# An attention and expert kernel: the weighted values summed on POOL, TensorE's order changed, expert words loaded earlier

## The edit

Four things are done.
- POOL adds the second and third weighted value into the first, with two more operations a group, and TensorE transposes the sum alone: 4 transposes a group, not 12. `s_pv` now counts every operation, by `summed(g) = 3 * done(g)`; `prob` may be written again once the three products are read.
- In a TensorE step the queries go ahead of the attention, and the logits too go ahead of keys and values, except in the steps in which `late` is false.
- While t is below about 9 (`late` false), keys and values stand first of this part of the step on TensorE, and their eviction stands ahead of the attention's on ScalarE.
- The word of the next four blocks is loaded on TensorE after the up-products of the fourth block, and not ahead of those of the first.

```diff
+        def summed(g):
+            return W * done(g)
...
                     ins.then_inc(s_pv, 1)
+                    for j in range(1, W):
+                        pool.wait_ge(s_pv, summed(g) - W + j)
+                        pool.tensor_tensor(pv[:, 0], pv[:, 0], pv[:, j], ALU.add).then_inc(s_pv, 1)
...
-                wait(dve, s_pv, done(g - 1))
+                wait(dve, s_pv, summed(g - 1) - W + 1)
...
+                late = runs(t - 8, 1)
+                if runs(t - 1) and not late:
+                    keys(t, t - 1, (r - 1) % RING)
                 g, rg = t - 3, (r - 3) % RING
                 if runs(g):
                     act.wait_ge(s_atmm, done(g))
...
+                if runs(t - 1) and late:
+                    keys(t, t - 1, (r - 1) % RING)
...
+            def attention(t, g, rg):
+                pe.wait_ge(s_pv, summed(g))
+                wait(pe, s_at, done(g - 1))
+                for i in range(G):
+                    mm = pe.transpose(ps_t1[:, i], pv[:, 0, i], ident)
+                mm.then_inc(s_atmm, 1)
...
-                    pe.wait_ge(s_pv, done(g))
-                    wait(pe, s_at, done(g - 1))
-                    for i in range(G):
-                        for j in range(W):
-                            mm = turn(ps_t1[:, i], pv[:, j, i], i == 0 and j == 0, j == W - 1)
-                    mm.then_inc(s_atmm, 1)
...
+                late = runs(t - 8, 1)
+                if runs(t - 1) and not late:
+                    keys(t, t - 1, (r - 1) % RING)
+                if runs(t - 1):
+                    queries(t, t - 1, (r - 1) % RING)
+                if runs(t - 3):
+                    attention(t, t - 3, (r - 3) % RING)
+                if runs(t - 7, 1):
+                    logits(t, t - 7, (r - 7) % RING)
+                if runs(t - 1) and late:
+                    keys(t, t - 1, (r - 1) % RING)
+                if late:
+                    shared_out(t, t - 8)
...
-            words = {}
+            words = {0: word_of(pe, 0)}
...
-                if has(b) and (r == 0 or rb % BATCH == 0):
-                    words[rb // BATCH] = word_of(pe, (t - r) // BATCH - 1 if r == 0 else (t - r) // BATCH + rb // BATCH)
...
                     pe.matmul(ps_h[q][:, 2:4], xsT[:, q], up(eb), start=True, stop=True, skip_group_check=True).then_inc(s_hmm, 1)
+                    if rb % BATCH == BATCH - 1 and b + 1 < BLOCKS:
+                        words[b // BATCH + 1] = word_of(pe, b // BATCH + 1)
```

More of the change, by code:

```diff
@@ L897, in inverse_roots, with keys @@
                 act.activation(ln_rs[:, r % 2], ln_log[:], ACT.Exp, scale=-0.5).then_inc(s_rs, 1)
+            def keys(t, g, rg):
+                act.wait_ge(s_kvmm, done(g))
+                wait(act, s_pv, summed(g - 3))
+                at0 = 2 + G * rg
+                if isinstance(g, int) and g == 0:
+                    act.activation(kv[:, at0:at0 + 2], ps_kv[:, 0:2], ACT.Identity, scale=mask_l)
+                    act.activation(kv[:, at0 + 2:at0 + 4], ps_kv[:, 2:4], ACT.Identity).then_inc(s_kv, 1)
+                elif isinstance(g, int) and g == NG - 1:
+                    act.activation(kv[:, at0:at0 + 2], ps_kv[:, 0:2], ACT.Identity)
+                    act.activation(kv[:, at0 + 2:at0 + 4], ps_kv[:, 2:4], ACT.Identity, scale=mask_r).then_inc(s_kv, 1)
+                else:
+                    ins = act.activation(kv[:, at0:at0 + G], ps_kv[:], ACT.Identity)
+                    if rg == RING - 1:
+                        ins = act.activation(kv[:, 0:2], ps_kv[:, 2:4], ACT.Identity)
+                    ins.then_inc(s_kv, 1)
             def body(t, r):
@@ L1046, in _, with keys, logits, shared_out @@
             keep_warm(9)
+            def attention(t, g, rg):
[4 more added lines that the diff above has]
+                mm.then_inc(s_atmm, 1)
+            def keys(t, g, rg):
+                pe.wait_ge(s_xT, done(g))
+                wait(pe, s_kv, done(g - 1))
+                wait(pe, s_shid, done(t - 8, 1))
+                for h in range(2):
+                    for i in range(2 * h, 2 * h + 2):
+                        mm = pe.matmul(ps_kv[:, i].rearrange("p k d -> p (k d)"), xT[:, rg, i], wqkv[:, D:3 * D],
+                                       start=True, stop=True, skip_group_check=True)
+                mm.then_inc(s_kvmm, 1)
+            def logits(t, g, rg):
+                pe.wait_ge(s_x1T, done(g, 1))
+                for i in range(G):
+                    mm = pe.matmul(ps_logit[:, i], x1T[:, rg % 2, i], gate_t, start=True, stop=True, skip_group_check=True)
+                mm.then_inc(s_logit, 1)
+            def shared_out(t, g):
+                pe.wait_ge(s_shid, done(g, 1))
+                pe.wait_ge(s_gz, done(t - 5, 1))
+                for i in range(G):
+                    mm = pe.matmul(ps_z[:, i], sh_hT[:, i], wall[:, E, 2], start=True, stop=True, skip_group_check=True)
+                mm.then_inc(s_shout, 1)
+            def queries(t, g, rg):
+                wait(pe, s_prod, done(g - 1))
+                bias(ps_q[:], 0, D, G)
+                for i in range(G):
+                    mm = add(ps_q[:, i], xT[:, (rg - 1) % RING, G - 1] if i == 0 else xT[:, rg, i - 1], wqkv[:, 0:D], True)
+                mm.then_inc(s_qmm, 1)
             def body(t, r):
@@ L1124, in body @@
                     mm.then_inc(s_x1t, 1)
-                g, rg = t - 3, (r - 3) % RING
-                if runs(g):
-                    pe.wait_ge(s_pv, done(g))
-                    wait(pe, s_at, done(g - 1))
-                    for i in range(G):
-                        for j in range(W):
-                            mm = turn(ps_t1[:, i], pv[:, j, i], i == 0 and j == 0, j == W - 1)
-                    mm.then_inc(s_atmm, 1)
[L1133 to L1166, removed]
+                late = runs(t - 8, 1)
+                if runs(t - 1) and not late:
+                    keys(t, t - 1, (r - 1) % RING)
@@ L1167, in body @@
+                if runs(t - 1):
[8 more added lines that the diff above has]
+                    shared_out(t, t - 8)
+                if 1 <= t < 5:
                     keep_warm(6)
@@ L1194, in body @@
                 b, rb = t - 1, (r - 1) % RING3
-                if has(b) and (r == 0 or rb % BATCH == 0):
-                    words[rb // BATCH] = word_of(pe, (t - r) // BATCH - 1 if r == 0 else (t - r) // BATCH + rb // BATCH)
                 if has(b):
                     q = rb % 2
-                    ea, eb = experts(words[rb // BATCH], rb)
+                    ea, eb = experts(words[b // BATCH], rb)
                     pe.wait_ge(s_xsT, upto(b))
```

## What the kernel has to compute

```python
out_f = local_attn(windows(q, False), windows(k, False), windows(v, False))[:, :, 1, :]
out_r = local_attn(windows(q, True), windows(k, True), windows(v, True))[:, :, 1, :]
out = jnp.concatenate([out_f, out_r], axis=2) @ Wfb + bfb
# local_attn: attn = softmax(q.k / sqrt(8)) over 3 keys; o = sum over the 3 of attn * v
top_scores, sel = jax.lax.top_k(scores, TOP_K)
for e in range(NUM_EXPERTS):          # routed_in: the token times its score
    h = jax.nn.silu(xe @ w1[e]) * (xe @ w3[e])
    out_routed = out_routed + jnp.where(m, h @ w2[e], 0.0)
```

## Where the time went without the edit

| what | before |
|---|---|
| median of 3 runs | 512.47 us (511.85 to 513.18) |
| profiled execution, its own time | 509.05 us |
| span of that execution | 507.2 us |
| busy: PE, DVE, ACT, POOL | 425.2, 359.4, 331.6, 257.1 us |
| POOL pv (L474), 51 of them | 1081 ns each |
| transposes of pv on PE (L1032) | part of 204 records, 274 ns mean |
| first up-product of a block (L1202) | 184 records, idle before 10.2 us, mostly issue |

### Profiler output for the unedited kernel

The page is one execution under the profiler, slowest core; times in us unless marked ns, Lnnn a source line. Parts: engine busy times, 40 slices in busy tenths (PEclk is TensorE's granted clock), DMA queues, the critical chain, the costliest instruction groups (busy, mean ns, idle before and its releaser), DMA issues.

```text
span 507.2 us, 11063 instructions
## 1 busy us (share of the span) xinstructions
PE 425.2 (84%) x2710; PEld 343.1 (68%) x2710; DVE 359.4 (71%) x1589; ACT 331.6 (65%) x824; POOL 257.1 (51%) x261
## 2 busy tenths in 40 slices
PE   2578888899999999997977676888999999999930
PEld 0345777788888888876755334677988888888820
DVE  4385778889999999898655731567878777787750
ACT  1545689999999999977877302555666666666610
POOL 2022244326666555565545350145676767676772
PEclk9999999999999999999968887999999999999975
DMA  5421011112221211121112153445333434433200
GB/s 173 156 85 42 22 41 43 41 44 85 85 84 56 73 53 42 54 75 42 45 42 85 43 201 106 125 128 131 103 106 106 108 92 106 109 104 103 78 0 0
DMA packets 28949, 40.80 MB, mean 80 GB/s; under 512 B 5402, under 2 KB 21542, under 8 KB 28762
## 3 DMA queue, kind: packets, MB, share of 16 engines
q1 hardware_dynamic: 21866, 26.43, 18.5%
q0 software_dynamic: 6016, 12.74, 7.2%
q10 hardware_dynamic: 1008, 0.93, 0.5%
HBM read 23.50 MB, written 18.41 MB: 83 GB/s over the span
## 4 chain that ended last, share of the span: by engine, by line
PE 57%; ACT 9%; issue 7%; DVE 5%; SPq 5%; POOL 3%; DMA 1%; POOLq 0%; DVEq 0%; ACTq 0%
PE ps_kv L1202 8%; PE ps_kv L1203 7%; PE ps_y L1035 5%; PE ps_kv L1140 3%; PE ps_kv L1115 3%; PE ps_z L1035 3%; PE ps_t L1032 2%; PE ps_kv L1116 2%; PE ps_t L1148 2%; ACT yT L935 2%; PE ps_q L1035 2%; PE ps_z L1156 2%; PE ps_y L1211 2%; PE ps_q L1211 2%; PE ps_y L1210 2%
## 5 line engine op out<-in xcount | busy, mean ns | idle before, releaser
L502 POOL DMA_INDIRECT out<-xs x92 | 92.1, 1001 | 57.4 <-DVE xs L861 40.6
L474 POOL TENSOR_TENSOR pv<-kv,prob 128x512 f32<-128x512 f32 x51 | 53.8, 1081 | 108.3 <-DVE prob L685 108.3
L1011 ACT ACTIVATE silu<-ps_kv,xs 128x128 f32<-128x128 f32 x184 | 57.5, 363 | 61.4 <-PE ps_kv L1203 59.6
L463 POOL DMA_INDIRECT queue_dram<-x1g,slot x64 | 63.8, 997 | 27.2 <-issue 16.8
L1202 PE MATMUL ps_kv<-wall,xsT 128*128 x184 | 59.9, 408 | 10.2 <-issue 5.5
L829 DVE SCALAR_TENSOR_TENSOR hid<-ps_kv,xs,silu 128x128 f32<-128x128 f32 x184 | 55.9, 346 | 17.3 <-ACT silu L1011 17.0
L1203 PE MATMUL ps_kv<-wall,xsT 128*128 x184 | 55.7, 385 | 0.0
L1202 PEld LDWEIGHTS ps_kv<-wall,xsT 128*128 128x128 f32 x184 | 28.1, 193 | 18.2 <-issue 17.5
L861 DVE TENSOR_SCALAR xs<-xs,o_mv,o_rs 128x128 f32<-128x128 f32 x92 | 31.7, 348 | 10.5 <-POOL o_rs L497 10.5
L1203 PEld LDWEIGHTS ps_kv<-wall,xsT 128*128 128x128 f32 x184 | 35.5, 194 | 5.1
L1004 ACT ACTIVATE xsT<-ps_t 128x128 f32<-128x128 f32 x92 | 25.1, 273 | 18.8 <-PE ps_t L1193 18.7
(11 more groups left out here) (163 smaller groups left out, 1083.0 us busy)
## 6 DMA issues: line engine op xcount, KB each, us to landing
xs<-queue_dram SPq DMA_DIRECT2D x92, 130.0 KB, 2.1
x_both<-in_L_attn_input_feature SPq DMA_DIRECT2D x31, 256.0 KB, 3.0
queue_dram<-pad SPq DMA_DIRECT2D x22, 130.0 KB, 2.0
wall<-in_experts SPq DMA_DIRECT2D x1, 1728.0 KB, 10.9
out<-xs POOLq DMA_INDIRECT x92, 2.3
queue_dram<-x1g,slot POOLq DMA_INDIRECT x64, 2.7
queue_dram<-pad ACTq DMA_DIRECT2D x7, 130.0 KB, 3.8
packed<-in_packed SPq DMA_DIRECT2D x1, 674.5 KB, 4.1
```

Of the source, the lines that this page charges most:

```text
L463: pool.indirect_dma_start(queue_dram, bass.IndirectOffsetOnAxis(ap=slot[:, rg, i:i + 1], axis=0), x1g[:, rg, i], None).then_inc(s_queue[rg ...
L474: ins = pool.tensor_tensor(pv[:, j].rearrange("p g (h d) -> p g h d", h=HEADS), kv[:, G * rg + j:G * rg + j + G, 1].rearrange("p g (h d) - ...
L502: pool.indirect_dma_start(out_rows, bass.IndirectOffsetOnAxis(ap=xs[:, rb, WHERE:WHERE + 1].bitcast(U32), axis=0), xs[:, rb, D:2 * D], Non ...
L1011: ins = act.activation(silu[:, q, k], ps_h[q][:, 2 * k], ACT.Silu, scale=xs[:, rb, SCORE + k:SCORE + k + 1])
```

## Forecast, written ahead of the run

TensorE was taken to set the pace, with DVE and ScalarE only 6 to 8% behind in full steps. Gains of 4 + 1 + 8 = 13 us off 512.5 gave 499.5 us, range 493 to 508.

## Measured

Change in run time: -1.4%.

The changed kernel takes 505.52 us (504.46 to 506.53, 4 runs) against 512.83 us (511.85 to 514.32) of the kernel before: ratio 0.9855, 95% interval 0.9822 to 0.9888, so 7.3 us faster. The profiled span is 502.3 us where before it was 507.2. That trace of before was one of its shortest executions (509.05 us, median 512.83), so the two traces differ by 4.9 us only.

What follows compares the result with a forecast made beforehand.

Steps and rivals of the forecast that it cites:

- Full steps: First stage, nine full steps (t from 8 to 16): about half of the 0.87 us freed on TensorE arrives, about 4 us.
- Words: Second stage: each load of a word costs 0.44 us, 23 times, 10 us; mostly hidden behind two pairs, about 8 us back.
- Filling and draining: First stage, filling and draining steps, which wait on chains across engines: perhaps 1 us more of gain.
- The strongest way to a slower kernel: Both stages: load gap only moves, order delays steps, POOL sums hold up filling; about 516 us; slower given 0.07.
- a gap that only moves: Second stage, in the slower case: the register load lets products ahead drain before TensorE goes on, so its gap stays.
- The 0.3 us a step that it gave the order: First stage, slower case: keys and values behind the attention make ScalarE and the next step's start later by 0.3 us.

## Looking back

### Why the prediction came out as it did

The prediction was 499.5 us, 13 us faster, as a sum of three gains; 505.5 us were measured, 7.3 us faster. The direction and the range (493 to 508) held. The main cause of the measured gain is the early load of the expert words in the second stage: with it alone the kernel took 503.9 us, ratio 0.9821 to before, against 0.9855 of the whole change, intervals overlapping. The rest of the change shows no gain: with the new order and the early load, but without the sums on POOL, the kernel took 517.6 us, so the order costs about 14 us and the sums give about 12 back.

- **Full steps, predicted 4 us: right in mechanism, near in size.** About half of the 0.87 us that the eight transposes leave free was to arrive, because ScalarE limits next. Steps went from 13.9 to 13.3 us, and the time from the ninth to the 17th product of queries and keys fell by 4.4 us. Without the sums on POOL a step took 14.1 us under the new order and 13.8 under the old: so the sums give 0.8 us, nearly all of the 0.87, and the order takes 0.3 of it. ScalarE now waits for keys and values, 2.4 us in seven steps, as forecast; that this wait is the 0.3 us was not tested.
- **Words, predicted 8 us: the sum came near by luck, two terms in it were wrong.** From the 16th to the last block 139.5 us became 130.8. But the latency of a load was not mostly hidden: behind the up-products it still costs 0.2 to 0.3 us of 0.44. And there were not 23 loads: the kernel before loads a word a second time every 16th step, and four blocks with such a pair took 8.1 us, now 6.8 to 6.9. The pairs bring about 5 us, the hidden part about 3.6. Both gains belong to the same edit; their shares are read from the traces.
- **Filling and draining, predicted 1 us of gain: this is the step that failed.** The steps in which the pipeline fills and drains were to give "perhaps 1 us more"; this became a loss of 7.7 us in the filling (74.6 to 82.4 us between the first and the eighth product of queries and keys). The drain was 0.5 us shorter in these two traces, but varied from 80.6 to 85.6 us between runs, so no gain is shown there. The prediction checked only that the sums end in time and not what the idle time on TensorE does to its clock. TensorE now waits 9.8 us in all for ScalarE's normalised rows, once 2.56 us where it was 0.58, and its clock drops to the lower level for part of the steps: sixteen products that took 2.05 us took 3.46 and 3.78. The cost is the order's: with the sums left out the filling still took 86.6 us, and with the early load alone, under the old order, 74.6. Giving back ScalarE's part of the order did not mend it: with keys and values evicted last again on ScalarE alone the filling took 88.2 us and the kernel 509.5.

That the clock is most of this loss is shown by filling the waits with idle products: the clock was 1.00 in every step, the filling took 77.0 us and the kernel 501.4; the remaining 2.3 us were not taken apart. Neither TensorE's smaller load nor keys and values first is needed for the fall, as two runs with one part undone show. With the weighted values summed on TensorE again the clock still fell (0.86 to 0.88) and the kernel took 517.6 us; with keys and values last again on both engines it fell in the earlier steps (0.74 to 0.88), and the kernel took 512.4 us. Without added idle products only the first stage of the kernel before, in its own trace and in that with the early load alone, kept 1.00 from the first product of queries and keys to the eighth. All kernels in which the clock fell there have the queries ahead of the attention on TensorE; no run undid this, so it stays a suspect, and what tips the clock is left open.

Here the Trainium skill bears on the case: "TensorE: Matmul & The Clock Gate", Part 1, describes TensorE's half rate as the state it returns to without activity, with work bringing the full rate back. The runs agree: one step with the same instructions took 10.4 us at a granted clock of 1.00 and 13.2 us at 0.74, and more products, idle ones, made the kernel faster.

The strongest way to a slower kernel that the prediction named, a gap that only moves, was half true (the load kept half its price), and the filling steps did get longer, though not by the sums on POOL that it blamed: without them the filling was no shorter (86.6 us). The 0.3 us a step that it gave the order is what the full steps showed (14.1 against 13.8). Its 516 us were not reached: the second stage gave 8.7 us and the full steps 4.4.

### What to carry to other kernels

Before taking work from TensorE or putting it in another order, ask what it does in the time it gains: where it waits for another engine, in the filling of a pipeline above all, idle time may be paid a second time in clock, and the stretch to compare is the granted clock window by window. Count loads of registers in the unrolled program and not in the loop's idea of it: here the reloads where a ring of buffers begins anew gave more time back than all ordinary loads together. Where a change has several parts, run them one by one: here one part alone reaches the whole gain, and the new order costs about what the sums give.

### What the runs showed of the hardware

- A register load on TensorE behind 0.87 us of up-products (two pairs, 0.43 us from start to start) still opened a gap of 0.11 to 0.23 us ahead of the next product. Behind a single transpose, in the kernel before, a load cost 0.44 us, so the products issued ahead of it hid only a part.
- On POOL an addition of 128x512 values in place took 1271 ns, a multiplication of 128x512 values with weights broadcast over 8 elements 1081 ns.
- The granted clock in the profile can be wrong in the first microseconds. In the run with idle products in steps 5 to 8, a window and the timeline of TensorE:

```profile
20.00:22.00 2.00, 2.00 (x7) 1.00 0.37 136
```

```profile
20.24 3.62 PE L1075 MATMUL ps_kv<-packed,xT 128*128 128x256 f32 x8
```

The window says 1.00, but these eight products take 3.62 us where in a full step they took 1.89, so they ran at the lower level. The duration of a known group of products is the safer reading.
